# A graph layer and a Mamba block: the loop over pairs of chunks written out, and the folded bias summed per partition first

### Which function is being tuned?

```python
x = x + (adj @ (layernorm(x) @ weight) + bias)
x = x + ffn(layernorm(x)[None])[0]

def ffn(x):
    h = x @ W_fc1.T + b_fc1                      # 256 -> 512
    xz = h @ W_in.T                              # 512 -> 2 x 1024
    u, z = split(xz)
    u = silu(causal_conv(u, conv_w, 4 taps) + conv_b)
    dt, B, C = split(u @ W_xproj.T, [32, 48])
    delta = softplus(dt @ W_dt.T + b_dt)
    # scan over the 8192 rows, 16 states for each of 1024 channels:
    # h = exp(delta * A) * h + delta * u * B;   y = sum(h * C) + u * D
    y = y * silu(z)
    return (y @ W_out.T) @ W_fc2.T + b_fc2
```

### Which lines change?

The loop over pairs 1 to 14 is replaced, on all five engines, by a Python loop, so that each pair has instructions of its own and every wait names a constant. For the folded bias, VectorE first forms `wsum[p, e] = sum over k of win[p, k, e] * b1[k, p]` in four operations of 128 x 2048; TensorE then multiplies each 128-column block of `wsum` by a column of ones, 16 matmuls in place of 64, and waits for the semaphore `bias_sum` before it. `wsum` lies in the storage of `du`, which is not in use yet.

```diff
--- before.py
+++ after.py
@@ -241,6 +241,7 @@
 
         win = bc[:, :, :, :].rearrange("p a b t -> p (a b t)").rearrange("p (k e) -> p k e", k=DMT)
         wout = bx[:, :, :].rearrange("p a t -> p (a t)").rearrange("p (k e) -> p k e", k=DMT)
+        wsum = du[:, :, :].rearrange("p e t -> p (e t)")
         wg = pr[:, 0, :].rearrange("p (f o) -> p f o", f=FH)
         wf1 = z[:, 0, 0:4, :]
         wf2 = z[:, 0, 4:8, :]
@@ -273,6 +274,7 @@
         s_mm = sem("s_mm")
         s_out = sem("s_out")
         s_stored = [sem("s_stored0"), sem("s_stored1")]
+        bias_sum = sem("bias_sum")
         fold_mm = sem("fold_mm")
         fold_out = sem("fold_out")
         adj_landed = [sem(f"adj_landed{i}") for i in range(RING)]
@@ -417,7 +419,7 @@
                 if r == RING - 1:
                     load_xin(0, 1, True)
             iteration(0, first=True)
-            with sp.Fori(1, n_sup - 1) as s:
+            for s in range(1, n_sup - 1):
                 iteration(s)
             iteration(n_sup - 1, rest=False, begin=False)
             store_out(n_sup - 1, 1)
@@ -536,7 +538,7 @@
             for i in range(0, BX_AHEAD, 2):
                 unit_pair(0, 0, i)
             iteration(0)
-            with pool.Fori(1, n_sup - 1) as s:
+            for s in range(1, n_sup - 1):
                 iteration(s)
             iteration(n_sup - 1, following=False)
 
@@ -777,7 +779,7 @@
             for i in range(EX_AHEAD):
                 exps(0, 0, i)
             iteration(0, before=False)
-            with act.Fori(1, n_sup - 1) as s:
+            for s in range(1, n_sup - 1):
                 iteration(s)
             iteration(n_sup - 1, following=False)
             copy_y(n_sup - 1, 1, E - 1)
@@ -840,6 +842,14 @@
 
             dve.wait_ge(w_small, SP_SMALL)
             dve.wait_ge(st_zero, 2)
+            dve.wait_ge(w_big, SP_BIG)
+            for k in range(DMT):
+                by = cols[:, C_B1 + k:C_B1 + k + 1]
+                if k == 0:
+                    dve.tensor_scalar(wsum, win[:, k, :], by, None, ALU.mult).then_inc(bias_sum, 1)
+                else:
+                    dve.wait_ge(bias_sum, k)
+                    dve.scalar_tensor_tensor(wsum, win[:, k, :], by, wsum, ALU.mult, ALU.add).then_inc(bias_sum, 1)
 
             def read_gnn(s, h):
 
@@ -972,7 +982,7 @@
                 if i == AT_FIX[0]:
                     correct(0, 0, 0)
             iteration(0, before=False)
-            with dve.Fori(1, n_sup - 1) as s:
+            for s in range(1, n_sup - 1):
                 iteration(s)
             iteration(n_sup - 1, following=False)
             unit_mult(n_sup - 1, 1, SLOTS - 1)
@@ -1043,10 +1053,9 @@
                             ins = pe.matmul(dst[:, a * F:(a + 1) * F], wout[:, k, d * P:(d + 1) * P], wf2[:, k, :],
                                             start=(k == 0), stop=(k == DMT - 1))
                 else:
+                    pe.wait_ge(bias_sum, DMT)
                     for e in range(2 * E):
-                        for k in range(DMT):
-                            ins = pe.matmul(dst[:, e:e + 1], win[:, k, e * P:(e + 1) * P],
-                                            cols[:, C_B1 + k:C_B1 + k + 1], start=(k == 0), stop=(k == DMT - 1))
+                        ins = pe.matmul(dst[:, e:e + 1], wsum[:, e * P:(e + 1) * P], one[:, :], start=True, stop=True)
                 ins.then_inc(fold_mm, 1)
 
             def gnn(s, h, lo, hi):
@@ -1274,7 +1283,7 @@
                         spread(0, 0, n)
                 gnn(0, 1, i * g_first // SLOTS, (i + 1) * g_first // SLOTS)
             iteration(0, before=False)
-            with pe.Fori(1, n_sup - 1) as s:
+            for s in range(1, n_sup - 1):
                 iteration(s)
             iteration(n_sup - 1, following=False, begin=False)
             for j in itertools.chain(*SUM_ROWS[SLOTS:]):
```

### What does the profiler show before the change?

The page is one execution under the profiler, slowest core; times in us unless marked ns, Lnnn a source line. Parts: engine busy times, 40 slices in busy tenths (PEclk is TensorE's granted clock), DMA queues, the critical chain, the costliest instruction groups (busy, mean ns, idle before and its releaser), DMA issues.

```text
span 4632.5 us, 86842 instructions
## 1 busy us (share of the span) xinstructions
PE 4277.5 (92%) x22400; PEld 3631.8 (78%) x22400; DVE 4027.3 (87%) x5008; ACT 3542.9 (76%) x9516; POOL 3961.4 (86%) x3339
## 2 busy tenths in 40 slices
PE   7989999999999999999999999999999999999974
PEld 6878888787888878788887878878787887878753
DVE  6029999898998989899998989989898998989998
ACT  2048888787887878788787878878787887878885
POOL 1039999898998989899998989989898998989997
PEclk9899999999999999999999999999999999999976
DMA  6444333344443334343343444333343433334300
GB/s 238 146 151 144 125 126 124 111 151 133 137 133 113 129 113 151 129 142 129 112 130 115 151 127 144 128 110 127 120 148 127 142 128 115 124 124 146 107 1 5
DMA packets 311098, 585.84 MB, mean 126 GB/s; under 512 B 34736, under 2 KB 34992, under 8 KB 309968
## 3 DMA queue, kind: packets, MB, share of 16 engines
q1 hardware_dynamic: 310480, 578.99, 38.1%
HBM read 562.08 MB, written 16.78 MB: 125 GB/s over the span
## 4 chain that ended last, share of the span: by engine, by line
POOL 39%; PE 25%; issue 20%; DVE 8%; ACT 6%; POOLq 1%; DMA 1%; DVEq 0%; ACTq 0%; SPq 0%
POOL bx L460 30%; PE g L1065 8%; DVE hx L864 4%; PE m L1166 4%; PE y L1085 3%; PE m L1193 3%; POOL pr L475 3%; ACT bc L742 3%; POOL delta L495 2%; PE m L1118 2%; ACT hx L608 2%; POOL bx L467 1%; POOL du L501 1%; DVE pr L873 1%; POOL delta L498 1%
## 5 line engine op out<-in xcount | busy, mean ns | idle before, releaser
L864 DVE TENSOR_TENSOR_SCAN hx<-hx,bx 128x512 f32<-128x512 f32 x2048 | 2495.5, 1219 | 167.3 <-ACT hx L608 138.6
L460 POOL TENSOR_TENSOR bx<-du,bc 128x1024 f32<-128x1024 f32 x1024 | 2429.4, 2372 | 64.6 <-DVE hx L864 34.4
L1065 PE MATMUL g<-adj_sb,sup_sb 128*128 128x256 f32 x8192 | 1940.2, 382 | 1.9 <-DVE x1n L853 1.1
L608 ACT ACTIVATE hx<-delta,a_neg 128x256 f32<-128x256 f32 x4096 | 1789.8, 469 | 66.1
L1065 PEld LDWEIGHTS g<-adj_sb,sup_sb 128*128 128x128 f32 x8192 | 1511.3, 192 | 207.0 <-issue 20.6
L873 DVE TENSOR_TENSOR pr<-hx,bc 128x512 f32<-128x512 f32 x2048 | 1376.7, 672 | 125.6 <-PE y L1085 124.6
L1085 PE MATMUL y<-ident,pr 128*128 128x128 f32 x5632 | 781.6, 282 | 149.7 <-POOL pr L475 80.1
L1085 PEld LDWEIGHTS y<-ident,pr 128*128 128x128 f32 x5632 | 683.6, 146 | 253.5 <-issue 96.3
L475 POOL TENSOR_TENSOR pr<-pr 128x512 f32<-128x512 f32 x640 | 813.9, 1272 | 3.0 <-issue 3.0
L604 ACT ACTIVATE state<-hx 128x2 f32<-128x2 f32 x2044 | 336.9, 165 | 459.8 <-DVE pr L873 440.4
L1193 PE MATMUL m<-xc,wc 128*128 128x256 f32 x2048 | 486.0, 380 | 2.8 <-ACT uraw L644 2.8
(11 more groups left out here) (97 smaller groups left out, 3330.6 us busy)
## 6 DMA issues: line engine op xcount, KB each, us to landing
adj_sb<-adj_g SPq DMA_DIRECT2D x1024, 256.0 KB, 2.8
sup_sb<-support SPq DMA_DIRECT2D x1024, 256.0 KB, 3.3
delta<-x_tok SPq DMA_DIRECT2D x16, 512.0 KB, 3.7
support<-ysb SPq DMA_DIRECT2D x16, 512.0 KB, 2.9
xin<-x_fm SPq DMA_DIRECT2D x32, 256.0 KB, 2.6
out<-ob SPq DMA_DIRECT2D x32, 256.0 KB, 2.0
bc<-w_in_t SPq DMA_DIRECT2D x2, 2048.0 KB, 11.9
bx<-w_out SPq DMA_DIRECT2D x2, 1024.0 KB, 10.2
```

Of the source, the lines that this page charges most:

```text
L460: pool.tensor_tensor(bx[:, k:k + 2, :].rearrange("p s (a t) -> p (s a) t", a=2), v, bc[:, 0, np_:np_ + 2, :].rearrange("p s (a t) -> p (s ...
L608: ins = act.activation(hx_bank[i % HX_RING][:, a * T:(a + 1) * T], delta[:, d, :], ACT.Exp, scale=a_neg[:, n:n + 1])
L864: dve.tensor_tensor_scan(hx, hx, bx[:, i % BX_RING, :], 0.0, ALU.mult, ALU.add).then_inc(scan_done, 1)
L1065: ins = pe.matmul(g_bank[:, f * T:(f + 1) * T], sup_sb[:, r % RING, kt % KL * F + f * P:kt % KL * F + (f + 1) * P], adj_sb[:, r % RING, kt ...
```

### How long did it take before?

| what | value |
|---|---|
| time, median of 3 runs | 4628.81 us (4627.37 to 4629.73) |
| profiled execution, its own time | 4634.34 us |
| its span in the profile | 4632.5 us |
| busy: TensorE, VectorE, ScalarE, GpSimd | 92%, 87%, 76%, 86% of the span |
| chain of work that ended last, by engine | GpSimd 39%, TensorE 25%, issue 20%, VectorE 8%, ScalarE 6% |
| DMA queues that carry instructions | 3.57 MB and 3.28 MB |
| mean granted TensorE clock, share of full speed | 0.966 |

### Faster or slower?

Faster: a run takes 2.7% less time than it did.

The changed kernel takes 4503.33 us (median of 3 runs, 4497.23 to 4508.56) against 4628.81 us, a ratio of 0.9725 with a 95% interval of 0.9706 to 0.9744: 125 us less.

A forecast was written before the change was run, and what follows sets the result against it. The loop was taken as bounded by the dance of the engines within a pair of chunks, VectorE and GpSimd busiest, and by the return to its head. Sum: 4628.8 - 101 - 17 = 4511 us, range 4490 to 4540.

The forecast's parts named there:

- the pairs: Loop over pairs: writing it out removes thirteen returns to the loop's head, 13 x 7.8 = 101 us.
- The prologue: Ahead of the loop: the folded bias shrinks from 23.18 us to about 5.8 us on TensorE, so 17 us go.
- 7.8 us a return: Loop's head: thirteen pairs take 270.95 us each, against 263.2 us for two chunks without a return; the return costs about 7.8 us.
- What bounds a pair: Within a pair of chunks: the dance of the engines, VectorE and GpSimd busy for some 123 of 131 us.
- Register counts: Waits in the loop: they cost nothing, 131.3 us a chunk with register waits against 131.5 us written out.
- A quarter of the passes: Folded bias on TensorE: of 128 passes in 23.18 us a quarter stays, about 5.8 us.
- VectorE's four operations: Prologue: four new 128x2048 operations, 11 us together, hidden because VectorE sits idle 122.5 us up to 228 us.
- The way to the other side: Written-out pairs: fetching straight-line code stops TensorE 5.1 us three times a pair, adding over 140 us, about 4655 us; slower 0.03.

### Why was the prediction right in its sum and wrong in its shares?

**The sum.** Forecast were 4511 us (4490 to 4540) and faster; measured were 4503 us. Forecast for the pairs were 101 us, measured 100: thirteen passes went from 270.95 to 263.3 us. This was not luck: that a written-out pair runs at 263 us could be read in the kernel before, whose first pair was written out already, and that end point holds whatever a return is made of. The prologue was forecast at 17 us; VectorE's first normalization started 24 us earlier (204.49 us in place of 228.18), and most of the 8 us between 4511 and 4503 lie there.

**The main cause.** Of the 125 us about 100 lie in the pairs, and of these about 66 go with one thing: at each of 13 returns to the loop's head TensorE stopped twice, and the second stop is gone. At a return the branch took 3.7 us in place of 83 ns at the loop's exit; then TensorE ran one register operation and stood another 3.4 us, 5.1 us in all without a matmul. The second stop was an accident of place: the loop's head lay just ahead of the end of a 16 KB packet of instructions, so that TensorE had to wait for two packets, one behind the other, before the work went on. Four useless matmuls ahead of the loop, which moved the head by 16 instructions, took the kernel before from 4634.55 to 4567.93 us; the new bias with 47 useless matmuls, which put the head back to within three instructions of its old place, took 4631.68 us. So the place alone is worth about 67 us; by the length of a pass it is 4.7 to 5.5 us at each of 13 returns. Where in memory a packet ends was not read from the program; it is inferred. But the packets' own times fit: in the kernel before both the branch and the second stop end 1.3 us after a packet has come, and with the head three instructions earlier the stop came three instructions later in the loop. The Trainium skill, page "Runtime: NRT & Kernel Launch", section "Instruction fetch mechanics", says that instructions are refilled in blocks of 16 KiB, 256 instructions, and that a taken branch whose target is not in the current window has to fetch the block before execution goes on. The trace agrees: 16.4 KB a packet on TensorE's queue (3.57 MB in 218) and 3.7 us a branch, which ends behind its packet.

The other 34 us of the pairs are what a return costs besides, on all five engines. With the new bias and only TensorE's loop kept the kernel took 4534.4 us, with only the other four kept 4538.18 us: 29 and 31 us above the full change, each give or take about 12. How the cost is divided among the engines stays open.

**The step that failed: the shares.** The prediction gave 17 us to the new bias and 101 us to the writing out, as if they were independent. With the new bias alone, all five loops kept, the kernel took 4546.14 us beside 4634.69: 88 us, of which about 21 lie in the prologue and 66 in the loop. Writing the loops out on top of it gave 39 us more (0.981 less 0.9725 of 4634.69 us). The two parts overlap: written out, the kernel has no return whose head could lie well or badly, so what each part gives depends on which is made first. What the writing out alone would have given, with the old bias, was not tried; by the pairs it is about 100 us, an estimate, and in that order the prediction's shares would come out nearly as stated. The prediction read one figure, 7.8 us a return, as the price of any return. It was 5.1 us of accident and 2.6 us (265.8 less 263.3) of a price that stays with a better-placed head. The warning stood in the trace of the kernel before: the branch takes 3.7 us and TensorE stands 5.1 us, with a register operation between two stops.

**What bounds a pair.** The prediction named VectorE and GpSimd, busy for some 123 of 131 us. TensorE was busier: from 560 to 691 us of the kernel before, in a stretch without a return, 126.8 us of 131, with VectorE at 121.7 and GpSimd at 123.6. In the kernel after 81% of the chain that ended last lie on TensorE. The sum did not use this reading, and so it took no harm.

**Why a stop of 3.4 us costs over 5.** Busy times in stretches of the kernel before (stretch, its us, then busy time of PE, PEld, DVE, ACT and POOL with counts, the granted clock, DMA's share, GB/s), a return at 1112.9 us and what follows:

```profile
1113.00:1120.00 7.00, 1.89 (x10) 1.33 (x9) 4.30 (x5) 2.59 (x7) 4.66 (x3) 0.94 0.31 101
1120.00:1122.00 2.00, 2.00 (x10) 1.87 (x11) 0.69 (x1) 0.00 (x0) 1.86 (x3) 0.50 0.00 0
1122.00:1124.00 2.00, 2.00 (x8) 1.47 (x7) 0.10 (x1) 1.67 (x5) 1.86 (x3) 0.50 0.03 8
1124.00:1126.00 2.00, 2.00 (x6) 1.53 (x6) 1.71 (x2) 1.31 (x4) 2.00 (x2) 0.50 0.28 48
1126.00:1128.00 2.00, 2.00 (x18) 1.90 (x17) 0.00 (x0) 0.00 (x0) 1.86 (x3) 1.00 0.60 214
```

After the stand TensorE works at a granted clock of 0.50, the lower of its two levels (1.2 GHz), up to 1126 us, though PE is busy throughout from 1120 us. With the new bias alone the clock falls behind a return too, but for a shorter time (0.52 from 1091 to 1094 us, 0.95 from 1094 to 1100). By these rows the longer time at the lower clock is worth some 1.3 us of work at full clock, an estimate: 3 us lost of the 6, as against 1.4 of 3 and 0.3 of 6. With the stop's own 3.4 us that makes 4.7, beside the 4.7 to 5.5 us measured. That the clock is the reason is argued so; no run varied it by itself.

**Register counts.** That they cost next to nothing was right: a chunk in the loop with counts in registers and no return took 131.3 us, a written-out one 131.5 us, and with the loops over two pairs, all counts of fourteen pairs in registers and 6 returns, the kernel took 4520.43 us, 14 us above the full change, returns included.

**The bias.** A quarter of the passes was priced at a quarter of the time, 5.8 us; they took 3.63 us. The old passes ran mostly at the lower clock, 0.50, as the busy times of the kernel before show over the bias:

```profile
145.00:152.00 7.00, 7.00 (x53) 6.93 (x52) 0.00 (x0) 0.60 (x1) 0.00 (x0) 0.84 0.00 0
152.00:168.00 16.00, 16.00 (x76) 16.00 (x77) 0.00 (x0) 0.00 (x0) 0.00 (x0) 0.50 0.00 1
```

and the 32 new ones are over before it falls, in the kernel after:

```profile
143.00:146.50 3.50, 3.50 (x34) 3.50 (x32) 0.00 (x0) 0.60 (x1) 0.00 (x0) 1.00 0.00 0
146.50:150.00 3.50, 3.50 (x11) 2.81 (x11) 0.00 (x0) 0.18 (x1) 0.00 (x0) 0.51 0.00 0
```

VectorE's four operations took 8.4 us, forecast 11, and were done 31 us before TensorE came to them.

**The way to the other side did not come about.** Straight-line code might have stopped TensorE several times in a pair. It did not: in the kernel after no matmul waits for "issue", and the longest such wait of a weight load of the sums is 0.7 us. One larger row remains:

```profile
PEld m L1143 <- issue: 99.7, 31, 6.7
PE m L1143 <- DVE x1n L863: 88.3, 31, 6.5
```

The matmuls behind these weight loads wait for VectorE's `x1n`, as they did in the kernel before (98.5 us, 31 times), so this is not a wait for instructions. TensorE's instructions come in 175 packets where the loop took 218; there, each return fetched anew. The price that the prediction put on this case, 4655 us, was too low by its own terms: 4511 us holds no stop of 5.1 us any more, so three in each of fourteen pairs would add 214 us and give about 4725.

### What carries over to other kernels?

In this kernel a loop had a price at every return, and the larger part of it hung on where the loop's head lay in the packets in which instructions come; a change far ahead of the loop made it faster by moving it. So before a gain in a loop is credited to what was changed elsewhere, look at the branch and the first instructions behind it, and move the head by a few idle instructions to see what the place is worth. Where code size allows, writing the loop out is worth a try: here it took away both parts of the price.

### What did the runs show of the hardware that was not expected?

TensorE's queue carries instructions in packets of 16.4 KB; the other engines' queue q14 carries them in packets of 8.2 KB (3.28 MB in 400). The Trainium skill, page "Runtime: NRT & Kernel Launch", section "Instruction fetch mechanics", speaks of blocks of 16 KiB for every engine. The measurement decides here; whether two of the smaller packets make one block is not shown.

In the kernel before the granted clock fell during the one-column matmuls of the bias, though TensorE did not stand: PE is busy for the whole of 152 to 168 us, and the clock there is 0.50, the lower level, where it was 1.00 in the folds ahead of them. With 63 matmuls of one column in place of 16 the bias took 22.8 us for the 126 records in the trace, 0.18 us each, in place of 0.113.
